# Two graph attentions: where the residual is added, and how the softmax row sums are formed

**Profile.** How to read it: one execution, slowest core, us unless ns; L and a number is a source line. 1 busy time by engine, 2 the same in 40 slices (tenths; PEclk the granted TensorE clock), 3 DMA queues, 4 the chain that set the end, 5 groups by cost and what they waited for, 6 DMA issues and landing times. The chain is left out here.

```text
span 1415.5 us, 37499 instructions
## 1 busy us (share of the span) xinstructions
PE 1238.0 (87%) x10370; PEld 1146.5 (81%) x10418; DVE 1221.2 (86%) x4839; ACT 975.5 (69%) x3172; POOL 824.4 (58%) x864
## 2 busy tenths in 40 slices
PE   4888888825999999986999999999983699999997
PEld 3777777725999999985888788887882699999997
DVE  2799999957999999975899889999975599999997
ACT  3887778603666666655988888888960366666665
POOL 0156666676555555554548767877766355555554
PEclk9999999856999999997999899999975799999999
DMA  6911111111222222219200000000001122222221
GB/s 186 189 33 32 33 36 34 38 45 37 73 68 67 73 67 72 65 37 252 63 1 25 25 17 25 25 23 23 23 26 37 50 65 66 73 68 70 72 71 34
DMA packets 114407, 82.03 MB, mean 58 GB/s; under 512 B 23239, under 2 KB 105691, under 8 KB 114208
## 3 DMA queue, kind: packets, MB, share of 16 engines
q1 hardware_dynamic: 96096, 45.38, 13.2%
q0 software_dynamic: 18112, 34.27, 7.3%
HBM read 43.44 MB, written 39.66 MB: 59 GB/s over the span
## 5 line engine op out<-in xcount | busy, mean ns | idle before, releaser
L879 ACT ACTIVATE hh<-bank,wst 128x128 f32<-128x128 f32 x1240 | 353.7, 368 | 185.6 <-PE bank L706 185.6
L706 PE MATMUL bank<-xsT,wst 128*128 128x128 f32 x2480 | 331.6, 278 | 0.0
L718 PE MATMUL bank<-experts,hh 128*128 x2480 | 329.5, 276 | 1.1 <-ACT hh L879 1.1
L461 POOL DMA_INDIRECT rows_by_pair<-X,idx_rows x256 | 251.1, 981 | 98.3 <-issue 70.6
L706 PEld LDWEIGHTS bank<-xsT,wst 128*128 128x128 f32 x2480 | 305.4, 194 | 0.0
L718 PEld LDWEIGHTS bank<-experts,hh 128*128 128x128 f32 x2480 | 303.7, 193 | 1.4 <-issue 1.4
L483 POOL DMA_INDIRECT out_dram<-yo,xs x155 | 160.8, 1037 | 146.2 <-issue 80.7
L483 POOL DMA_INDIRECT between_blocks<-yo,xs x155 | 162.2, 1046 | 137.4 <-DVE yo L1301 73.3
L780 ACT ACTIVATE ps<-es,negm 128x128 f32<-128x128 f32 x512 | 164.0, 407 | 0.0
L1281 DVE COPY wst<-experts 128x258 f32 x620 | 155.5, 293 | 0.6
L1278 DVE TENSOR_SCALAR xsn<-xs 128x128 f32<-128x128 f32 x310 | 111.2, 359 | 49.6 <-DMA xs<-rows_by_pair 31.2
(11 more groups left out here) (150 smaller groups left out, 2410.1 us busy)
## 6 DMA issues: line engine op xcount, KB each, us to landing
xs<-rows_by_pair SPq DMA_DIRECT2D x310, 66.5 KB
X<-in_x_dram SPq DMA_DIRECT2D x32, 256.0 KB, 4.0
X<-between_blocks SPq DMA_DIRECT2D x32, 256.0 KB, 4.0
experts<-in_L_ffn_W_dram SPq DMA_DIRECT2D x32, 128.0 KB, 2.6
rows_by_pair<-X,idx_rows POOLq DMA_INDIRECT x256, 2.3
between_blocks<-yo,xs POOLq DMA_INDIRECT x155
out_dram<-yo,xs POOLq DMA_INDIRECT x155
rows_by_pair<-no_row SPq DMA_DIRECT2D x1, 1862.0 KB, 15.3
```

Of the source, the lines that this page charges most:

```text
L461: pool.indirect_dma_start(rows_dram, bass.IndirectOffsetOnAxis(ap=idx_rows[l][:, n:n + 1], axis=0), X[:, n, :], None).then_inc(scattered, 16)
L706: mm = pe.matmul(HH_[k][:, c * P:(c + 1) * P], wst[k][:, c // 2, (c % 2) * P:(c % 2 + 1) * P], xsT[k % 2][:, :], start=True, stop=True)
L718: mm = pe.matmul(y, hh[k % 2][:, 2 * e + c, :], w2_c.rearrange("p a d -> p (a d)"), start=(c == 0), stop=(c == 1))
L879: ins = act.activation(hh[k % 2][:, c, :], HH_[k][:, c * P:(c + 1) * P], func, bias=wst[k][:, c // 2, HID + c % 2:HID + c % 2 + 1])
```

**Starting point.**

| what | value |
|---|---|
| median of 3 runs (lowest to highest) | 1410.43 us (1409.03 to 1411.78) |
| the profiled execution: its own time / its span | 1417.33 us / 1415.5 us |
| busy share of the span: TensorE / VectorE / ScalarE / GpSimd | 87% / 86% / 69% / 58% |
| 53 to 275 us (first attention): TensorE / VectorE / ScalarE / GpSimd busy | 194.06 / 209.47 / 175.69 / 128.13 us of 222 |
| 335 to 660 us (first experts) | 307.69 / 289.47 / 207.34 / 175.97 us of 325 |
| 664 to 1025 us (second attention) | 340.21 / 334.77 / 318.65 / 254.45 us of 361 |
| 1060 to 1400 us (second experts) | 301.72 / 291.98 / 201.89 / 184.59 us of 340 |
| granted TensorE clock in these four (1.00 is full speed) | 0.93 / 0.96 / 0.97 / 0.92 |

**Computes.**

```python
# first attention (H = 1, hs = 128); second: the same for each of 4 heads, hs = 32
h = matmul(x, W)                                    # x is the layer norm of the residual stream
e = leaky_relu(s1[:, :, None] + s2[:, None, :], 0.2)    # s1 = h a1, s2 = h a2
e = where(adj > 0, e, -9e15)
att = softmax(e, axis=-1)                           # exp(e - max) / row sum
x = x + elu(matmul(att, h))
```

**Change tried.** In the first attention VectorE, and no longer GpSimd, adds the activated products to X, taking off the surplus of 1 in the same instruction; the routing's placing is moved a few instructions down. In the second attention ScalarE accumulates the row sums while it writes the exponentials; the column of ones is gone; one inversion and one weighing per step stand in place of two halves; the negated maximum is formed in the same unit as the maximum. GpSimd still adds the activated products there.

```diff
-        hs1 = [sb(f"hs1{k}", [P, QG * HEADS[1], P // HEADS[1] + 1]) for k in range(4)]
-        rowsum = [sb(f"rowsum{k}", [P, QG]) for k in range(4)]
+        rowsum = [sb(f"rowsum{k}", [P, QG * max(HEADS)]) for k in range(4)]
...
 # GpSimd
-                    q = t - 4 - 2 * l
-                    if 0 <= q < NQ:
-                        add_elu(l, q)
+                    if l and 0 <= t - 6 < NQ:
+                        add_elu(t - 6)
...
 # TensorE, mix
-                            c = (u % 2 * H + i) * (hs + 1)
-                            mm = pe.matmul(O_[u // 2][:, c:c + hs + 1], p_i, hs1[ph][:, u * H + i, :],
-                                           start=True, stop=True)
+                            c = slice(u * P + i * hs, u * P + (i + 1) * hs)
+                        mm = pe.matmul(O_[ph % 2][:, c], p_i, hsb[ph][:, c], start=True, stop=True)
...
 # ScalarE, exps
-                            if l == 0:
-                                ins = act.activation(p_i, e_i, ACT.Exp, bias=negm[ph][:, i:i + 1],
-                                                     accum_out=rowsum[ph][:, i:i + 1])
-                            else:
-                                ins = act.activation(p_i, e_i, ACT.Exp, bias=negm[u][:, i:i + 1])
+                            ins = act.activation(ps[k][:, i * P:(i + 1) * P], es[k][:, i * P:(i + 1) * P], ACT.Exp,
+                                                 bias=negm[ph if l == 0 else u][:, i:i + 1],
+                                                 accum_out=rowsum[ph][:, 4 * u + i:4 * u + i + 1])
...
 # VectorE: one invert_sums and one weigh for all heads, in place of invert_half and weigh_half
+                dve.reciprocal(rinv[:, 0:QG * H], rowsum[j][:, 0:QG * H]).then_inc(rinv_done, 1)
...
+                def residual(t, j):
...
+                    dve.wait_ge(elu_done, t - 3)
+                    dve.scalar_tensor_tensor(xcols(t - 4, 0, P), mn[j % 2][:, :].rearrange("p (g d) -> p g d", g=QG),
+                                             -1.0, xcols(t - 4, 0, P), ALU.add, ALU.add).then_inc(resid_done, 1)
...
 # VectorE, order of a step of the first attention
                         negated_leaky_max(t, j, 0)
-                        place(t, 0)
                         row_stats(t, 1)
                         first(t, 1)
-                        place(t, 1)
+                        place(t, 0)
                         row_stats(t, 0)
                         first(t, 2)
+                        place(t, 1)
...
                         second(t, 0)
                         second(t, 1)
+                        residual(t, j)
                         weights(t, 3)
...
 # VectorE, order of a step of the second attention
-                            if u == 0:
-                                invert_half(t - 5, 1)
-                            elif u == 2:
-                                invert_half(t - 4, 0)
-                            negated_leaky_max(t, j, u)
+                            if u == 1:
+                                invert_sums(*late[0:2])
                             leaky(t, j, u)
...
                             if u == 0:
-                                weigh_half(t - 5, 1)
                                 first(t, 1)
                             elif u == 1:
+                                weigh(*late[0:2])
                                 first(t, 4)
                             elif u == 2:
-                                weigh_half(t - 4, 0)
...
+                            negated_leaky_max(t, j, u)
```

More of the change, by code:

```diff
@@ L384, in _ @@
             pool.memset(neghalf[:, :, :], -0.5)
-            for k in range(4):
-                pool.memset(hs1[k][:, :, P // HEADS[1]:], 1.0)
             pool.memset(minus_one[:, :], -1.0)
@@ L423, in scale_rows, with add_elu @@
                                    ALU.mult).then_inc(xn_ready, 1)
-            def add_elu(l, q):
+            def add_elu(q):
                 rows = X[:, QG * q:QG * q + QG, 0:P]
-                pool.wait_ge(elu_done, l * NQ + q + 1)
+                pool.wait_ge(elu_done, NQ + q + 1)
                 pool.tensor_tensor(rows, rows, mn[q % 2][:, :].rearrange("p (g d) -> p g d", g=QG),
@@ L592, in mix @@
                         pe.wait_ge(h_copied, G + 1)
-                    if l == 0:
                         wait(pe, hp_done, G - 1)
-                    elif u % 2 == 0:
-                        pe.wait_ge(hp_done, NQ + 2 * (q - 1) + u // 2 + 1)
                     pe.wait_ge(pT_copied, n + 1)
@@ L601, in mix @@
                             c = slice(i * P, (i + 1) * P)
-                            mm = pe.matmul(O_[ph % 2][:, c], p_i, hsb[ph][:, c], start=True, stop=True)
                         else:
-                            c = (u % 2 * H + i) * (hs + 1)
-                            mm = pe.matmul(O_[u // 2][:, c:c + hs + 1], p_i, hs1[ph][:, u * H + i, :],
-                                           start=True, stop=True)
+                            c = slice(u * P + i * hs, u * P + (i + 1) * hs)
+                        mm = pe.matmul(O_[ph % 2][:, c], p_i, hsb[ph][:, c], start=True, stop=True)
                     mm.then_inc(o_done, 1)
@@ L753, in copy_h @@
                         act.wait_ge(h_done, l * NQ + t)
-                        if l == 0:
-                            act.activation(hsb[(j - 1) % 4][:, :], H_[:, :], ACT.Copy, bias=1.0).then_inc(h_copied, 1)
-                        else:
-                            act.activation(hs1[(j - 1) % 4][:, :, 0:P // H],
-                                           H_[:, :].rearrange("p (b c) -> p b c", b=QG * H), ACT.Copy,
-                                           bias=1.0).then_inc(h_copied, 1)
+                        act.activation(hsb[(j - 1) % 4][:, :], H_[:, :], ACT.Copy, bias=1.0).then_inc(h_copied, 1)
                 def rectify(t, j, u0):
@@ L774, in exps @@
                         for i in range(4):
-                            p_i, e_i = ps[k][:, i * P:(i + 1) * P], es[k][:, i * P:(i + 1) * P]
-                            if l == 0:
-                                ins = act.activation(p_i, e_i, ACT.Exp, bias=negm[ph][:, i:i + 1],
-                                                     accum_out=rowsum[ph][:, i:i + 1])
-                            else:
-                                ins = act.activation(p_i, e_i, ACT.Exp, bias=negm[u][:, i:i + 1])
+                            ins = act.activation(ps[k][:, i * P:(i + 1) * P], es[k][:, i * P:(i + 1) * P], ACT.Exp,
+                                                 bias=negm[ph if l == 0 else u][:, i:i + 1],
+                                                 accum_out=rowsum[ph][:, 4 * u + i:4 * u + i + 1])
                         ins.then_inc(p_done, 1)
@@ L792, in exp_less @@
                     if there(t, 4, NQ):
-                        act.wait_ge(hp_done, (1 + l) * (t - 3) + l * NQ)
+                        act.wait_ge(hp_done, l * NQ + t - 3)
                         act.activation(ex[j % 2][:, :], hp[j % 2][:, :], ACT.Exp,
@@ L963, in negated_leaky_max @@
                 def negated_leaky_max(t, j, u0):
-                    q, ph, u, n, exists = unit(l, t, j, u0, "leaky")
+                    q, ph, u, n, exists = unit(l, t, j, u0, None)
                     if not exists:
@@ L983, in invert_sums @@
                         return
-                    dve.wait_ge(o_done, t - 3)
-                    dve.reciprocal(rinv[:, 0:QG], rowsum[j][:, :]).then_inc(rinv_done, 1)
+                    dve.wait_ge(o_done, t - 3 if l == 0 else NQ + (t - 3) * QG)
+                    dve.reciprocal(rinv[:, 0:QG * H], rowsum[j][:, 0:QG * H]).then_inc(rinv_done, 1)
                 def weigh(t, j):
@@ L989, in weigh @@
                         return
+                    G = l * NQ + t - 4
                     k = j % 2
[L991 to L1015, removed]
+                    dve.wait_ge(rinv_done, G + 1)
+                    dve.tensor_tensor(hp[k][:, :].rearrange("p (b c) -> p b c", b=QG * H),
+                                      O_[j % 2][:, :].rearrange("p (b c) -> p b c", b=QG * H),
+                                      each(rinv[:, 0:QG * H], P // H), ALU.mult).then_inc(hp_done, 1)
                 def elu(t, j):
@@ L1022, in elu @@
                     dve.wait_ge(ex_done, l * NQ + t - 3)
-                    wait(dve, resid_done, l * NQ + t - 5)
+                    if l:
+                        wait(dve, resid_done, NQ + t - 5)
                     dve.scalar_tensor_tensor(mn[k][:, :], ex[k][:, :], 1.0, hp[k][:, :], ALU.min,
                                              ALU.max).then_inc(elu_done, 1)
+                def residual(t, j):
+                    if not there(t, 4, NQ):
+                        return
+                    dve.wait_ge(elu_done, t - 3)
+                    dve.scalar_tensor_tensor(xcols(t - 4, 0, P), mn[j % 2][:, :].rearrange("p (g d) -> p g d", g=QG),
```

(3 more changed lines are left out.)

**Predicted.** VectorE was taken to bound the first attention, ScalarE and VectorE to be near their limit in the second. 13 us off and some 20 us more summed to +7 us: 1417 us, between 1402 and 1434.

**After the run.** Change in run time: -0.79%.

The changed kernel takes 1398.86 us (median of 6 runs, 1396.8 to 1403.11) where the kernel before takes 1409.79 us (median of 6, 1406.49 to 1415.25): ratio 0.9921, 95% interval 0.9897 to 0.9946.

The account below looks back on a forecast made before the run.

Parts of the forecast that it names:

- the same two terms: First attention: 13 us taken off; second attention: some 20 us more in 32 steps; the sum +7 us.
- GpSimd's addition blocks VectorE for 1.0 us a step: First attention: a small VectorE multiplication takes 1.18 us beside GpSimd's addition, estimated 0.2 us unblocked; about 1.0 us per step ends.
- an addition on VectorE costs 0.6 us: First attention: one added 512-column VectorE instruction, 0.68 us, less about 0.08 us of overlap.
- the later placing hides 0.2 us: First attention: placing later can hide its wait for TensorE, 4.0 us in 17 steps, about 0.2 us per step.
- a loop of ScalarE and TensorE: First attention: the two alternate in a loop nearly as long, so 13 us is taken off instead of 19 us.
- accumulating costs ScalarE 1.56 us a step: Second attention: four units' accumulation adds 1.56 us to ScalarE's 11.0 us busy per step; 12.6 us needed without any wait.
- VectorE would lose half a microsecond of work a step: Second attention: VectorE, at 57.88 of 60 us, loses only about half a microsecond of inversion, weighing and waiting.
- two engines near their limit, waiting on each other: Second attention: ScalarE and VectorE should give steps of about 13.1 us, 0.6 us more, some 20 us in 32 steps.
- The strongest way to a faster kernel: ScalarE's idle time leaves 5 us of accumulation instead of 20, first attention gains 17: about 1398 us; chance of faster 0.24.

**Why the prediction was wrong.**

The kernel is 11 us faster because the first attention gains 21 us and the second loses 8 to 11 us. With the first attention's part alone it took 1390.7 us against 1411.5 us before, with the second's alone 1422.2 us (10.7 us of loss); with both parts it took 1398.9 us, 8.2 us more than with the first's alone. The forecast had the same two terms with the same signs, 13 us of gain and 20 us of loss; each was mis-sized, both towards slower, so that the sum came out with the wrong sign.

**That GpSimd's addition blocks VectorE for 1.0 us a step: right.** The two small multiplications took 1176 and 1179 ns while GpSimd added to X, and 224 and 171 ns once VectorE did the addition; the forecast's estimate for them was 0.2 us. The Trainium skill, SBUF — State Buffer, section "Who interferes with whom", says that a VectorE instruction with two inputs in SBUF contends with a GpSimd instruction that reads SBUF, and that the pair of ports they share is an exclusive lock. By that rule the two multiplications, both with two SBUF inputs, wait for the addition's end, and the trace agrees: 222.28 us plus 1.18 us against 222.24 us plus 1.18 us.

**That an addition on VectorE costs 0.6 us, so 0.4 us a step are left, and the later placing hides 0.2 us: right, slightly low.** The addition alone shortened each step by 0.47 or 0.48 us and took 16.0 us off the time (1395.5 us); the placing took another 0.37 us off every second step, 0.19 us on average, and 4.8 us off the time (1390.7 us).

**That a loop of ScalarE and TensorE keeps a third of it: wrong, by 8 us.** The forecast worked out 19 us and took 13, with no row for the loop; 20.8 us came. The steps went from 8.58 and 7.69 us to 7.74 and 7.21 us, and VectorE was still busy 196.90 of 205 us after, so no other engine had become the limit. What was taken for a loop had slack in it: ScalarE's wait for TensorE before it copies `h` shrank from 22.8 to 12.4 us in 17 steps when VectorE's part got shorter.

**That accumulating costs ScalarE 1.56 us a step and that it would need 12.6 us without any wait: right, 0.2 us high.** The step became 12.55 us, with ScalarE busy 59.16 of 60 us, which is 12.4 us a step.

**That VectorE would lose half a microsecond of work a step in the second attention: wrong, though it didn't set the step there.** In eight steps its inversions and weighings fell from 9.8 to 7.3 us, but its busy time went from 96.52 to 97.86 us. What grew are the negated maxima, which the change moved; an instruction of the routing that took 1.03 us beside GpSimd's addition before takes 0.21 us after. VectorE's groups of the negated maxima in eight steps (from 874.12 us before, from 828.32 us after), then one of them after beside GpSimd's addition:

```profile
L969 DVE SCALAR_TENSOR_TENSOR negm<-nmx 128x4 f32<-128x4 f32 x32 | 7.5, 233 | 0.0
L952 DVE SCALAR_TENSOR_TENSOR negm<-nmx 128x4 f32<-128x4 f32 x32 | 16.1, 502 | 0.1
```

```profile
871.53 1.21 POOL L426 TENSOR_TENSOR X<-X,mn 128x512 f32<-128x512 f32 x1
871.65 1.11 DVE L952 SCALAR_TENSOR_TENSOR negm<-nmx 128x4 f32<-128x4 f32 x1
```

Undisturbed it takes about 0.15 us; here it ends within 0.02 us of the addition. The blocking that the first attention lost is still there in the second, where GpSimd goes on adding: it went from one instruction to another.

**That two engines near their limit, waiting on each other, make it 13.1 us: wrong, and this is the step that failed most.** The forecast added half a microsecond of mutual waiting per step to a sum of ScalarE's work, from no row. It did not come: ScalarE's waits for VectorE's maxima fell from 28.8 us in 260 us to 2.8 us, and the step, 12.55 us, ended within 0.2 us of the busier engine's own work. Compared with the undisturbed steps before (12.26 and 12.50 us in turn), the change costs 0.2 us in a step of the steady stretch, not 0.6.

**Where the loss really sits was not forecast.** With the accumulation taken out, the row sums being a constant, the kernel took 1385.8 us, 13.1 us less than with it. In the traces 10.9 of 13.5 us of that lie where the pipeline fills and drains. 7.9 us come while it fills: there VectorE has little or no routing work, ScalarE is busy all the time, and the accumulation comes through nearly whole (12.21 us against 10.75 us a step). 3.0 us come in the last six steps, 1.9 of them in one step in which the granted clock was 0.72 and TensorE, not ScalarE, was nearly always busy (13.54 of 13.81 us); whether the accumulation brought that on isn't shown. In the steady stretch VectorE alone makes the step about 12.45 us without the accumulation, so ScalarE's idle 1.4 us a step took it in.

The rest of the second attention's change gained 4.9 us: without the accumulation the whole change took 1385.8 us, the first attention's part alone 1390.7 us. That gain was not forecast either. In the traces it doesn't sit in the usual step (12.35 and 12.54 us without the accumulation, 12.26 and 12.50 before) but in the slow steps of the steady stretch: all three traces with the second attention as before have five or six of 13.6 to 14.3 us, 7 to 9 us in all, and none of the three with it as changed has any. So against the first attention's part alone, the 21 steady steps of the changed kernel took 4.7 us less (264.9 against 269.6 us), the filling 7.2 and the last six steps 2.5 us more.

**The strongest way to a faster kernel, as the forecast put it, is nearly what happened:** idle time takes in most of the accumulation, and the first attention gains more than 13 us. It gave 5 us of loss and 17 of gain, 1398 us; the runs gave 8 to 11 and 21, 1398.9 us. That the totals agree within 1 us is luck: both terms were 3 to 6 us too small.

**What to carry to other kernels.**

Where two engines alternate in a deep pipeline and both are nearly full, take the larger of their sums of work as the step (here 12.4 us for a step of 12.55), and add waiting only where the rows show a wait that the change can't shorten. Work put on an engine with idle time costs little in the steady stretch and nearly its full price where that engine sets the step, here while the pipeline fills, so such a stretch needs a sum of its own. An instruction that takes five to seven times its usual duration beside an instruction of GpSimd, as two did here, is a cost of the latter; moving the addition to the blocked engine can be cheaper than leaving it.

**What was not expected of the hardware.**

An accumulated 128-column exponential costs ScalarE about 0.1 us more than a plain one (1.56 us for four in the first attention; 1.16 us for four plain ones in the second before), although its trace record of reading the accumulator is some 190 ns long there: half of it overlaps the next exponential.

The granted TensorE clock fell in the second attention before (to a mean of 0.75 of full speed in one step, 0.87 two steps on), though TensorE was busy 12.33 of 12.50 us at 1.00 in the step ahead; each such pair of falls cost some 4.5 us over three steps. Just ahead of each of the four falls TensorE had paused, for 1.28, 1.51, 1.52 and 1.52 us, waiting for VectorE's leaky scores; pauses of 1.33 and 1.27 us, at 754 and 888 us, brought no fall. After the change these pauses are shorter, and from 729 to 979 us the clock is 1.00. TensorE's waits for the leaky scores, from 740 to 1000 us before and from 720 to 980 us after (us in total, times, longest):

```profile
PE bank L557 <- DVE es L978: 14.1, 12, 1.5
PE bank L553 <- DVE es L961: 6.8, 11, 0.8
```

Without the accumulation the clock stays at 1.00 too (706 to 969 us), at steps in which TensorE is busy 99%. So the falls go with the second attention as it was, and it isn't the accumulation that ended them; whether the longer pauses set them off was not tried and stays open.
